# Dense graph attention in blocks of 512 queries in place of 256

## The chip, the cores and the metric

The program runs on one core of one Trainium2 chip. The metric is the device time of one launch, in microseconds (us). The core's engines are named as the profile names them: PE (TensorE matmul), PEld (its weight loads), DVE (VectorE), ACT (ScalarE), POOL (GpSimd) and SP (SyncE, which here only issues DMAs). Each engine takes its own instructions in order; semaphores tie the engines together.

## What is computed

```python
h = relu(layernorm(x))                        # x: 4096 x 256, adj: 4096 x 4096 of zeros and ones
x = x + first_block(h, adj)                   # a graph layer with two masked softmaxes
h = relu(layernorm(x))
for l in range(2):                            # the two attention layers, g0 and g1
    Wh, Ws = split(h @ W_stack[l], 2)         # 4096 x 256 each
    a = softmax(Wh @ Ws.T, axis=-1) * adj     # 4096 x 4096
    h = leaky_relu(a @ Wh + h, 0.01)
out = x + h
```

The change lies in the two attention layers. The first block is the same before and after.

## The kernel before

**Number format.** A float32 operand of a matrix product is split into a high and a low part of a 1-pass type (fp32r). One product is three matmuls, high by high, high by low and low by high (`three_products`, lines 80 to 82).

**A layer has two stages.** Stage a (lines 901 to 1072, names g0a and g1a) reads the 4096 rows in 8 quads of 512, turns them (`vt_hi`, `vt_lo`: features on partitions), and projects them to value rows. The value rows, split in two parts, stay in SBUF as `wh_parts` (32 tiles of 128 rows, both parts: 64 KB of each partition). Stage b (lines 1075 to 1489, names g0b and g1b) is the attention itself.

**Stage b.** Queries go in `BLOCKS` = 16 blocks of `BLOCK` = 256, keys in chunks of `CHUNK` = 4 tiles of 128, so a block has `PER` = 8 chunks and a layer has 128. The scores of a chunk lie with keys on partitions and queries on columns: 4 tiles of 128 x 256, that is 1024 elements of each partition. For one chunk:

- PE `score` (L1413): 4 tiles x 6 matmuls of 256 columns, stationary `vt`, moving `q_block`, into one of three PSUM banks (`score_psum`, two tiles in a bank).
- DVE `join_max` (L1285): a running maximum over the keys, one instruction for each bank. ACT `take_half` (L1240) then copies the bank to the slab in SBUF, and that frees the bank for PE.
- Some steps later: DVE `shift` (L1313) adds the negated maximum, ACT `exponential` (L1246), DVE `weight` (L1323) multiplies by the adjacency and writes `masked_psum`, ACT `high_part` (L1251) and DVE `low_part` (L1330) split the result into `part_hi` and `part_lo`; POOL `add_up` (L1210) sums the unmasked exponentials over the keys.
- PE `weigh` (L1455): 4 tiles x 2 query halves x 3 = 24 matmuls of 256 columns, stationary `part`, moving `wh_parts`, summed in `acc` (queries on partitions) over the whole block.

Once a block: `queries` (12 matmuls of 256 columns, split by `q_high` and `q_low`), `fold_max`, two transposes `turn_max`, `negate_max`, four matmuls `spread`, `sum_fold`, two transposes `turn_sum`, `totals`, `drain` (acc times the inverse sum, plus the residual row, read from `acc` directly), `leak` on DVE, in g1 `add_residual` on POOL, and the store.

**What sets the order.** All engines walk the same steps n = 0, 1, 2, ..., written out by hand. At step n PE scores chunk n and weighs chunk n - `TO_WEIGH`; DVE shifts chunk n - `TO_SHIFT`, weighs by the adjacency and splits chunk n - `TO_SPLIT`. These distances are `PER` + 1, + 2, + 3, that is 9, 10 and 11 steps, because a block's maximum is known only after its last chunk. So a layer has 128 + 11 steps: in the first 11 PE only scores, in the last 11 it only weighs. `SLOTS` = 11 chunks of exponents are held in SBUF, four of them in `early`, a buffer that the next stage also uses for its first rows. SP keeps three chunks of adjacency ahead (`ADJ_SLOTS` = 3).

The order on DVE within a step is: `drain`, `weight`, `join_max` of the second bank of chunk n - 1, `fold_max`, `shift`, `q_low`, `low_part`, `negate_max`, `join_max` of the first bank of chunk n, `totals`, `leak` (lines 1366 to 1391).

Of the kernel before, what the change touches and what calls it, by code (L numbers as in the profile page):

```python
# [14 lines left out]
F32 = mybir.dt.float32  # L15
# [849 lines left out]
def attention_layer(nc, name, ident_r, source, norm, adj_blocks, residual, result, early, opening, following):  # L865
# [20 lines left out]
    with ExitStack() as ctx:  # L886
# [3 lines left out]
        wh_parts = keep.sbuf("wh_parts", [P, T, 2, D], F32R)  # L890
# [3 lines left out]
        adj_in = [keep.sem(f"adj_in{q}") for q in range(ADJ_SLOTS)]  # L894

        def fetch_adj(sp, a):
            b, k = divmod(a, PER)
            sp.dma_start(adj_ring[:, a % ADJ_SLOTS, :, :], adj_blocks[b, :, k * CHUNK:(k + 1) * CHUNK, :]
                         ).then_inc(adj_in[a % ADJ_SLOTS], 16)


        with ExitStack() as inner:
# [6 lines left out]
            w_turned = mem.sbuf("w_turned", [P, 2 * KT, D])  # L909

# [5 lines left out]
            w_hi_made = mem.sem("w_hi_made")  # L916
            w_lo_made = mem.sem("w_lo_made")
# [13 lines left out]
            def wh_to(c, o, high):  # L931
                tiles = BANK // D
                first = c * TURNS + o * tiles
                return wh_parts[:, first:first + tiles, 0 if high else 1, :]

            with nc.Block() as block:
                @block.sync
                def _(sp):
                    for c in range(ROWS, QUADS):
                        sp.wait_ge(v_turned, c - ROWS + 1)  # L940
                        opening.fetch_rows(sp, c)
                    for a in range(ADJ_SLOTS):
                        fetch_adj(sp, a)

                @block.scalar
                def _(act):
# [18 lines left out]
                    def out_high(c):  # L965
                        for o in range(OUTS):
# [15 lines left out]
                def _(dve):  # L982
                    if norm is not None:
# [3 lines left out]
                    dve.tensor_copy(w_hi[:], w_in[:, :, 0:D]).then_inc(w_hi_made, 1)  # L987
                    dve.wait_ge(w_hi_made, 1)
                    dve.tensor_tensor(w_lo[:], w_in[:, :, 0:D], w_hi[:].bitcast(F32), ALU.subtract
                                      ).then_inc(w_lo_made, 1)  # L990
# [28 lines left out]
                def _(pe):  # L1019
# [29 lines left out]
                    def project_quad(c):  # L1049
                        if c == 0:  # L1050
                            pe.wait_ge(w_lo_made, 1)
# [23 lines left out]
        with ExitStack() as inner:  # L1075
# [3 lines left out]
            part_hi = mem.sbuf("part_hi", [P, 2, CHUNK, BLOCK], F32R)  # L1079
            part_lo = mem.sbuf("part_lo", [P, 2, CHUNK, BLOCK], F32R)  # L1080
            q_block = mem.sbuf("q_block", [P, 2, 2, KT, BLOCK], F32R)
            max_wide = mem.sbuf("max_wide", [P, 2, BLOCK])
            max_fold = mem.sbuf("max_fold", [P, BLOCK])
            sum_wide = mem.sbuf("sum_wide", [P, 2, BLOCK])
            sum_fold = mem.sbuf("sum_fold", [P, BLOCK])
# [453 lines left out]
```

## Time and profile before

| | |
|---|---|
| median of 3 runs | 2595.66 us (2595.59 to 2595.88) |
| the profiled execution: time, span of its instructions | 2592.74 us, 2590.9 us |
| PE, PEld, DVE, ACT, POOL busy, share of the span | 96%, 91%, 85%, 65%, 59% |
| stages by time from the span's start | first block to about 925 us, g0a to 967, g0b to 1758, g1a to 1797, g1b to 2591 |
| DMA | 232.52 MB read, 12.58 MB written, 95 GB/s over the span |

A matmul's duration in the profile includes its way through the array, which overlaps the next one: consecutive matmuls stand closer than their durations. What one costs PE in a row of them is the distance between two starts. The durations of the other engines overlap a little in the same way (a DVE instruction of 1.22 us is followed by the next 1.14 us later). "Idle before" is what an engine waited just before an instruction, with the one that ended the wait.

### The profile page before, as it was taken

How to read it: one execution, taken by the hardware profiler on the slowest of the kernel's cores; microseconds unless marked ns; L12 is line 12 of the kernel's file. 1: busy time of each engine (PE TensorE's matmuls, PEld its weight loads, DVE VectorE, ACT ScalarE, POOL GpSimd, SP SyncE). 2: the span in 40 equal slices, each digit the busy share in tenths (PEclk: the TensorE clock that was granted, in tenths of full speed). 3: DMA queues.
4: the chain of work that ended last, by engine and by line, in shares of the span. 5: the costliest groups of instructions: out<-in, count | busy, mean ns of one | idle time of the engine just before them, and what ended most of it. 6: DMA issues, size and time to landing. Idle time of an engine off the chain costs nothing. (4 is left out here: it accounts for less than half of the span.)

```text
span 2590.9 us, 47911 instructions
## 1 busy us (share of the span) xinstructions
PE 2492.9 (96%) x18492; PEld 2359.4 (91%) x18492; DVE 2189.9 (85%) x2917; ACT 1685.0 (65%) x2316; POOL 1523.2 (59%) x932
## 2 busy tenths in 40 slices
PE   6799999999999979999999999988999999999997
PEld 5688888888888869999999999988999999999997
DVE  6899999999999647888888898895888888888888
ACT  5999999999999655555555555553555555555554
POOL 4899999999999702444444444450344444444446
PEclk9899999999999989999999999999999999999999
DMA  3323323233233121333333333242233333333333
GB/s 119 109 92 92 93 93 92 92 92 93 91 92 92 46 72 52 96 97 107 92 102 103 90 104 102 90 147 78 68 105 111 100 101 111 102 99 111 102 100 105
DMA packets 100979, 248.21 MB, mean 96 GB/s; under 512 B 9360, under 2 KB 51088, under 8 KB 100752
## 3 DMA queue, kind: packets, MB, share of 16 engines
q1 hardware_dynamic: 99424, 244.35, 30.7%
q8 instruction: 147, 2.41, 0.4%
q10 hardware_dynamic: 1328, 0.79, 0.1%
q14 instruction: 80, 0.66, 0.1%
HBM read 232.52 MB, written 12.58 MB: 95 GB/s over the span
## 5 line engine op out<-in xcount | busy, mean ns | idle before, releaser
L91 PE MATMUL l0b_acc<-l_h_parts,l0b_turned_hi 128*128 128x512 f32 x1984 | 726.6, 405 | 19.6 <-POOL l0b_turned_lo L614 19.4
L614 POOL TENSOR_TENSOR l0b_turned_lo<-l0b_turned,l0b_turned_hi 128x1024 fp32r<-128x1024 f32 x256 | 614.5, 2418 | 44.2 <-ACT l0b_turned_hi L651 42.4
L92 PE MATMUL l0b_acc<-l_h_parts,l0b_turned_lo 128*128 128x256 f32 x1984 | 558.3, 281 | 0.0
L91 PEld LDWEIGHTS l0b_acc<-l_h_parts,l0b_turned_hi 128*128 128x128 f32 x1984 | 375.9, 189 | 112.6 <-POOL l0b_turned_lo L614 29.7
L92 PEld LDWEIGHTS l0b_acc<-l_h_parts,l0b_turned_lo 128*128 128x128 f32 x1984 | 374.1, 189 | 0.8
L1219 POOL TENSOR_TENSOR g0b_sum_wide<-g0b_sum_wide,g0b_slab 128x512 f32<-128x512 f32 x150 | 194.5, 1297 | 250.3 <-DVE g0b_masked_psum L1327 244.0
L1219 POOL TENSOR_TENSOR g1b_sum_wide<-g1b_sum_wide,g1b_slab 128x512 f32<-128x512 f32 x150 | 196.2, 1308 | 212.4 <-DVE g1b_masked_psum L1327 205.7
L651 ACT CAST l0b_turned_hi<-l0b_turned 128x1024 fp32r<-128x1024 f32 x256 | 267.9, 1046 | 67.0 <-PE l0b_acc L92 50.0
L80 PE MATMUL g0b_acc<-g_wh_parts,g0b_part_hi 128*128 128x256 f32 x1024 | 293.6, 287 | 6.8 <-DVE g0b_part_lo L1333 5.7
L80 PE MATMUL g1b_acc<-g_wh_parts,g1b_part_hi 128*128 128x256 f32 x1024 | 293.6, 287 | 5.6 <-DVE g1b_part_lo L1333 4.5
L80 PE MATMUL g0b_score_psum<-g0b_q_block,g_vt_hi 128*128 128x256 f32 x1024 | 290.3, 284 | 2.5 <-DVE g0b_q_block L1363 1.4
L80 PE MATMUL g1b_score_psum<-g1b_q_block,g_vt_hi 128*128 128x256 f32 x1024 | 290.2, 283 | 2.0 <-DVE g1b_q_block L1363 1.4
L81 PE MATMUL g1b_score_psum<-g1b_q_block,g_vt_hi 128*128 128x256 f32 x1024 | 289.7, 283 | 0.0
L81 PE MATMUL g0b_score_psum<-g0b_q_block,g_vt_hi 128*128 128x256 f32 x1024 | 289.7, 283 | 0.0
L82 PE MATMUL g1b_score_psum<-g1b_q_block,g_vt_lo 128*128 128x256 f32 x1024 | 289.7, 283 | 0.0
L82 PE MATMUL g0b_score_psum<-g0b_q_block,g_vt_lo 128*128 128x256 f32 x1024 | 289.7, 283 | 0.0
L81 PE MATMUL g0b_acc<-g_wh_parts,g0b_part_hi 128*128 128x256 f32 x1024 | 289.7, 283 | 0.0
L81 PE MATMUL g1b_acc<-g_wh_parts,g1b_part_hi 128*128 128x256 f32 x1024 | 289.6, 283 | 0.0
L82 PE MATMUL g0b_acc<-g_wh_parts,g0b_part_lo 128*128 128x256 f32 x1024 | 289.6, 283 | 0.0
L82 PE MATMUL g1b_acc<-g_wh_parts,g1b_part_lo 128*128 128x256 f32 x1024 | 289.6, 283 | 0.0
L1254 ACT CAST g0b_part_hi<-g0b_masked_psum 128x1024 fp32r<-128x1024 f32 x128 | 130.1, 1016 | 232.1 <-PE g0b_acc L82 125.7
L1254 ACT CAST g1b_part_hi<-g1b_masked_psum 128x1024 fp32r<-128x1024 f32 x128 | 130.1, 1016 | 232.1 <-PE g1b_acc L82 125.5
(249 smaller groups left out, 7450.6 us busy)
## 6 DMA issues: line engine op xcount, KB each, us to landing
g_adj_ring<-in_adj_blocks_dram SPq DMA_DIRECT2D x256, 512.0 KB, 3.6
l_adj_ring<-in_adj_quads_dram SPq DMA_DIRECT2D x128, 512.0 KB, 3.6
l0b_x_in<-in_x_dram SPq DMA_DIRECT2D x32, 128.0 KB, 2.4
x_rows<-l0b_x SPq DMA_DIRECT2D x32, 128.0 KB, 2.4
all_early<-x_rows SPq DMA_DIRECT2D x8, 512.0 KB, 4.3
g0b_y<-x_rows SPq DMA_DIRECT2D x16, 256.0 KB, 4.0
v_rows<-g0b_y SPq DMA_DIRECT2D x16, 256.0 KB, 4.4
all_early<-v_rows SPq DMA_DIRECT2D x8, 512.0 KB, 4.4
```

Source lines behind the costliest of these rows:

```text
L80: pe.matmul(out, lhs_hi, rhs_hi, start=first, stop=False)
L81: pe.matmul(out, lhs_hi, rhs_lo, start=False, stop=False)
L82: return pe.matmul(out, lhs_lo, rhs_hi, start=False, stop=last)
L91: pe.matmul(out, lhs_hi, rhs, start=first, stop=False)
L92: return pe.matmul(out[:, width:], lhs_lo, rhs[:, :width], start=False, stop=False)
L614: pool.tensor_tensor(turned_lo[:, m % PART_RING, :, :], turned[:, m % TURN_RING, :, :], turned_hi[:, m % PART_RING, :, :].bitcast(F32), AL ...
L651: act.copy(turned_hi[:, m % PART_RING, :, :], turned[:, m % TURN_RING, :, :]).then_inc(hi_ready, 1)
L1219: pool.tensor_tensor(sum_wide[:], sum_wide[:], half_of(c, e), ALU.add).then_inc(summed, 1)
L1254: act.copy(part_hi[:, c % 2, :, :], masked_psum[:]).then_inc(hi_made, 1)
```

## The change

- **Blocks of 512 queries.** `BLOCK` 256 to 512, `CHUNK` 4 to 2: a chunk is 2 tiles of 128 x 512, the same 1024 elements of each partition. `BLOCKS` 16 to 8, `PER` 8 to 16, still 128 chunks. `TO_SHIFT`, `TO_SPLIT`, `TO_WEIGH` become 17, 18, 19; `SLOTS` 11 to 19. A layer walks 128 + 19 steps, and `ENDS` adds 5 for the last block's end.
- **Products 512 columns wide.** `score` is 2 tiles x 6 matmuls of 512 columns. `weigh` changes sides: value rows are stationary, `part_hi`/`part_lo` move, 2 tiles x 2 feature halves x 3 = 12 matmuls of 512 columns; `acc` then has features on partitions. `queries` is 12 matmuls of 512.
- **The output is turned back.** `copy_out` (ACT) copies `acc` to SBUF, `turn_out` (PE) makes 4 transposes in each of two consecutive steps, `drain` (DVE) takes the inverse sum and the residual behind `shift`, two instructions in each of these steps. `leak` moves from DVE to ACT (Prelu).
- **One ring of three PSUM banks** (`side_psum`) now serves scores, queries, the turned maximum, the turned sum and the turned output, in the order of `turns_of_step`; PE waits for a bank's last use (`wait_for_bank`). `fold_max` and `sum_fold` go, since a tile is 512 columns wide by itself.
- **Value rows streamed.** Stage a stores its value rows to DRAM (`store_wh`, 8 stores of 1 MB, through the buffer that is later `parts`); stage b fetches 512 KB of them for each chunk (`fetch_wh`), ahead of that step's adjacency and after the weighing of the chunk three before. `weight` waits for both (`chunk_in`, 32).

```diff
-    BLOCK = 256
+    BLOCK = BANK
-    CHUNK = 4
+    CHUNK = 2
-    SLOTS = 11
+    SLOTS = PER + 3
...
+            COPY_OUT, TURN_OUT, DRAIN = TURN_SUM + 1, (TURN_SUM + 2, TURN_SUM + 3), TURN_SUM + 4
+            ENDS = STEPS + 5
...
+            def turns_of_step(n):
+                b = block_at(n, Q_AT)
+                if b is not None and b + 1 < BLOCKS:
+                    yield from (("query", KT * (b + 1) + m) for m in range(KT))
+                if n < CHUNKS:
+                    yield "score", CHUNK * n
+                for k in range(2):
+                    b = block_at(n, TURN_OUT[k])
+                    if b is not None:
+                        yield "out", 2 * b + k
+                for kind, offset in (("max", TURN_MAX), ("sum", TURN_SUM)):
+                    b = block_at(n, offset)
+                    if b is not None:
+                        yield kind, b
+                if n < CHUNKS:
+                    yield "score", CHUNK * n + 1
+            def bank(kind, k):
+                return side_psum[:, turn_of[kind, k] % BANKS, :]
...
+                    def store_wh(c):
+                        sp.wait_ge(out_lo_made, OUTS * (c + 1))
+                        wait(sp, wh_stored, 16 * c)
+                        stage = wh_stage[:, (c % 2) * OUTS:(c % 2 + 1) * OUTS, :, :, :].bitcast(F32)
+                        sp.dma_start(wh_dram[:, c, :], stage.rearrange("p o t h d -> p (o t h d)")
+                                     ).then_inc(wh_stored, 16)
...
                     def out_high(c):
+                        wait(act, wh_stored, 16 * (c - 1))
...
+                    def fetch_wh(c):
+                        wait(sp, products, c - ADJ_SLOTS + 1)
+                        sp.dma_start(wh_ring[:, c % ADJ_SLOTS, :, :, :].rearrange("p t h d -> p (t h d)").bitcast(F32),
+                                     wh_by_chunk[:, c % PER, :]).then_inc(chunk_in[c % ADJ_SLOTS], 16)
...
-                        dve.wait_ge(adj_in[c % ADJ_SLOTS], 16 * (c // ADJ_SLOTS + 1))
+                        dve.wait_ge(chunk_in[c % ADJ_SLOTS], 32 * (c // ADJ_SLOTS + 1))
...
+                    def copy_out(b):
+                        act.wait_ge(products, PER * (b + 1))
+                        wait(act, out_turned, 2 * b)
+                        act.copy(turned_out[:], acc[:]).then_inc(out_copied, 1)
+                    def leak(b):
+                        act.wait_ge(scaled, SUBS * (b + 1))
+                        act.activation(y[:], y[:], ACT.Prelu, alpha=SLOPE_1).then_inc(leaky_made, 1)
...
                         if 0 <= n - TO_SHIFT < CHUNKS:
                             shift(n - TO_SHIFT)
+                        for k in range(2):
+                            b = block_at(n, TURN_OUT[k])
+                            if b is not None:
+                                drain(b, k)
...
                         if 0 <= n - TO_SPLIT < CHUNKS:
                             low_part(n - TO_SPLIT)
...
+                        if n < CHUNKS:
+                            join_max(n, 0)
...
+                        if n < CHUNKS:
+                            score(n, 0)
...
+                        if weighing and not late:
+                            weigh(n - TO_WEIGH, 0)
+                        for k in range(2):
+                            b = block_at(n, TURN_OUT[k])
+                            if b is not None:
+                                turn_out(b, k)
...
+                        if n < CHUNKS:
+                            score(n, 1)
...
+                        if weighing:
+                            weigh(n - TO_WEIGH, 1)
```

## Rows read from the trace of the kernel before

**Rows 1.** Windows view, one stretch of g1b: us, busy (x) by engine, PEclk, DMA

```profile
1860.00:2540.00 680.00, 680.00 (x5681) 680.00 (x5680) 596.17 (x703) 356.00 (x465) 322.68 (x254) 1.00 0.34 104
```

**Rows 2.** Timeline of PE, g0b: start us, us, engine, line, instruction

```profile
1300.31 0.28 PE L80 MATMUL g0b_acc<-g_wh_parts,g0b_part_hi 128*128 128x256 f32 x1
1300.43 0.28 PE L81 MATMUL g0b_acc<-g_wh_parts,g0b_part_hi 128*128 128x256 f32 x1
```

**Rows 3.** Chain of waits, g1b: start us, us, what

```profile
1965.80 0.22 PE g1b_side_psum L1433 x2
2014.18 0.22 PE g1b_side_psum L1433 x2
```

**Rows 4.** Timeline of PE, the first block, where 512 and 256 columns alternate

```profile
501.47 0.39 PE L91 MATMUL l0b_acc<-l_h_parts,l0b_turned_hi 128*128 128x512 f32 x1
501.69 0.28 PE L92 MATMUL l0b_acc<-l_h_parts,l0b_turned_lo 128*128 128x256 f32 x1
501.81 0.40 PE L91 MATMUL l0b_acc<-l_h_parts,l0b_turned_hi 128*128 128x512 f32 x1
502.05 0.28 PE L92 MATMUL l0b_acc<-l_h_parts,l0b_turned_lo 128*128 128x256 f32 x1
...
503.22 0.40 PE L91 MATMUL l0b_acc<-l_h_parts,l0b_turned_hi 128*128 128x512 f32 x1
```

**Rows 5.** Timeline of PE, the first block: four transposes in a row

```profile
504.31 0.60 PE L833 MATMUL l0b_means_psum<-all_ident_r,l0b_means 128*128 128x128 f32 x4
```

**Rows 6.** Groups by line and shape, DVE and ACT, g1b: busy us, mean ns, idle before

```profile
L1294 DVE TENSOR_TENSOR g1b_max_wide<-g1b_score_psum,g1b_max_wide 128x512 f32<-128x512 f32 x240 | 164.4, 685 | 50.4 <-PE g1b_score_psum L82 50.2
L1333 DVE TENSOR_TENSOR g1b_part_lo<-g1b_masked_psum,g1b_part_hi 128x1024 fp32r<-128x1024 f32 x128 | 156.1, 1220 | 1.3 <-ACT g1b_part_hi L1254 1.1
L1327 DVE TENSOR_TENSOR g1b_masked_psum<-g1b_slab,g_adj_ring 128x1024 f32<-128x1024 f32 x80 | 98.4, 1230 | 0.5
L1254 ACT CAST g1b_part_hi<-g1b_masked_psum 128x1024 fp32r<-128x1024 f32 x128 | 130.1, 1016 | 232.1 <-PE g1b_acc L82 125.5 <-DVE g1b_masked_psum L1327 106.6
L1244 ACT COPY g1b_slab<-g1b_score_psum 128x512 f32<-128x512 f32 x160 | 94.2, 588 | 70.9 <-DVE g1b_max_wide L1294 52.8 <-DVE g1b_max_wide L1292 18.1
```

**Rows 7.** DMA issues: KB each, median us from issue to landing

```profile
g_adj_ring<-in_adj_blocks_dram SPq DMA_DIRECT2D x256, 512.0 KB, 3.6
```

**Rows 8.** Timeline of DVE, g1b: a block's drain (two instructions)

```profile
2553.89 0.88 DVE L1352 SCALAR_TENSOR_TENSOR g1b_y<-g1b_acc,g1b_inverse,g1b_y 128x256 f32<-128x256 f32 x2 [0.36 <-PE g1b_acc L82]
```

**Rows 9.** Timeline of DVE, g1b: from the turned maximum to the next maximum

```profile
1869.30 0.42 DVE L1305 TENSOR_REDUCE g1b_neg_max<-g1b_side_psum 128x2 f32<-128x256 f32 x1 [0.22 <-PE g1b_side_psum L1433]
1870.04 0.69 DVE L1292 COPY g1b_max_wide<-g1b_score_psum 128x512 f32<-128x512 f32 x1
```

**Rows 10.** Timeline of DVE, the last steps of g1b: the same instruction of two steps

```profile
2562.77 1.24 DVE L1327 TENSOR_TENSOR g1b_masked_psum<-all_early,g_adj_ring 128x1024 f32<-128x1024 f32 x1
2566.45 1.23 DVE L1327 TENSOR_TENSOR g1b_masked_psum<-all_early,g_adj_ring 128x1024 f32<-128x1024 f32 x1
```

**Rows 11.** Timeline, the end of g1b: DVE, POOL and SP

```profile
2585.45 0.88 DVE L1352 SCALAR_TENSOR_TENSOR g1b_y<-g1b_acc,g1b_inverse,g1b_y 128x256 f32<-128x256 f32 x2 [0.86 <-PE g1b_acc L82]
2586.36 0.69 DVE L1358 SCALAR_TENSOR_TENSOR g1b_y<-g1b_y 128x512 f32<-128x512 f32 x1
2587.13 1.26 POOL L1229 TENSOR_TENSOR g1b_y<-g1b_y,g1b_extra_in 128x512 f32<-128x512 f32 x1 [3.70 <-DVE g1b_y L1358]
2588.41 0.38 SPq L1183 DMA_DIRECT2D out_dram<-g1b_y  x1
```

**Rows 12.** Timeline of ACT, stage g0a: value rows of two consecutive quads

```profile
949.25 1.04 ACT L968 CAST g_wh_parts<-g0a_out_psum 128x512 fp32r<-128x512 f32 x2
953.42 1.05 ACT L968 CAST g_wh_parts<-g0a_out_psum 128x512 fp32r<-128x512 f32 x2
```

**Rows 13.** Windows view, the first block's loads: columns as in rows 1

```profile
16.00:20.00 4.00, 3.05 (x25) 3.08 (x26) 3.90 (x17) 4.00 (x8) 3.46 (x2) 0.95 1.06 394
```

More of the change, by code:

```diff
@@ L931, in wh_to @@
             def wh_to(c, o, high):
[L932 to L934 removed]
+                return wh_stage[:, (OUTS * c + o) % STAGES, :, 0 if high else 1, :]
             with nc.Block() as block:
@@ L1256, in q_high @@
                     def q_high(b):
-                        act.wait_ge(q_made, b + 1)
-                        wait(act, score_made, HALVES * (b - 1))
-                        act.copy(q_block[:, b % 2, 0, :, :], q_bank(b)).then_inc(q_hi_made, 1)
+                        for m in range(KT):
+                            act.wait_ge(q_made, KT * b + m + 1)
+                            if m == 0:
+                                wait(act, score_made, CHUNK * PER * (b - 1))
+                            act.copy(q_block[:, b % 2, 0, m, :], bank("query", KT * b + m)).then_inc(q_hi_made, 1)
                     def normalise(b):
@@ L1366, in _ @@
                     q_low(0)
-                    for n in range(STEPS + 1):
-                        turning, drained = block_at(n, TURN_MAX), block_at(n, TURN_SUM + 1)
-                        if drained is not None:
-                            drain(drained)
+                    for n in range(ENDS):
                         if 0 <= n - TO_SPLIT < CHUNKS:
@@ L1447, in turn_sum @@
                     def turn_sum(b):
[L1448 to L1449 removed]
+                        pe.wait_ge(summed, CHUNK * PER * (b + 1))
+                        wait_for_bank("sum", b)
                         for i in range(SUBS):
[L1451 removed]
+                            last = pe.transpose(bank("sum", b)[:, i * P:(i + 1) * P], sum_wide[:, i * P:(i + 1) * P],
@@ L1452, in turn_sum, with turn_out @@
                                                 ident)
                         last.then_inc(sum_turned, 1)
-                    def weigh(c, q):
+                    def turn_out(b, k):
+                        pe.wait_ge(out_copied, b + 1)
+                        wait_for_bank("out", 2 * b + k)
+                        for i in range(SUBS // 2):
+                            here = slice((k * SUBS // 2 + i) * P, (k * SUBS // 2 + i + 1) * P)
+                            for d in range(KT):
+                                last = pe.transpose(bank("out", 2 * b + k)[:, i * D + d * P:i * D + (d + 1) * P],
+                                                    turned_out[:, d, here], ident)
+                        last.then_inc(out_turned, 1)
```

325 lines of the change are left out of this document (163 added, 162 removed).

## The prediction

> **What bounds the kernel now.** I read the windows view first, then PE's timeline at the finest grain, then the chain of waits, and only then the groups of the other engines. In a long stretch of g1b PE is busy 680.00 of 680 us, DVE 596 and ACT 356, at a granted clock of 1.00 [rows 1]: the attention stages are PE's. Busy time doesn't say how fast PE goes, the starts do: matmuls of 256 columns stand 0.12 us apart, in both products [rows 2]. A chunk is 48 of them, 5.76 us. The chain confirms it: a block of 8 chunks takes 2014.18 - 1965.80 = 48.38 us [rows 3], where 384 + 12 matmuls at 0.12 make 47.5 and eight small ones the rest. So what counts is the start-to-start time of a matmul of 512 columns, and every place where PE is made to wait.
>
> **1. Wide products.** The trace has no stream of 512 columns only, but the first block alternates 512 and 256. Four such pairs take 503.22 - 501.81 = 1.41 us, 0.353 a pair, of which the 256 takes 0.12 (502.05 minus 501.81 is 0.24, 501.81 minus 501.69 is 0.12) [rows 4]. So 512 columns cost 0.235: nearly twice 0.12, since the columns and not the instructions cost most. Bounds: below, the shortest distance in these rows, 501.69 - 501.47 = 0.22, with the rounding 0.226; above, twice 0.12 = 0.24. I take 0.235, the steady value of the nearest row. A layer has 6144 + 192 products before and half as many after: 6336 x 0.12 = 760.3 against 3168 x 0.235 = 744.5, a gain of 15.8 us, **31.7 in two layers** (0 to 88.7 by the bounds). A chunk then costs PE 24 x 0.235 = 5.64 us, one quarter (score of one tile, weighing of one tile) 1.41.
>
> The trace puts 512 columns at 0.235 [rows 4]. The Trainium skill (TensorE: Matmul & The Clock Gate, Back-to-back issue gap) gives columns / 2.4 GHz + 2.5 ns for isolated warm matmuls, 0.216 for 512 and 0.109 for 256. The trace agrees with neither, with 0.235 and 0.12; by the page's 0.216 the gain would be 152 in place of 31.7 (an estimate).
>
> **2. Turning the output.** Four transposes in a row take 0.60 us, the last of them some 0.27 of it, so they stand 0.11 apart [rows 5]. 64 a layer: 7.0, **14.0 in both**. The turns of maximum and sum and the spread are as many as before in all.
>
> **3. The bank that turn_out takes.** This is the wait that the change adds. Measure from the start S of a step on PE. score 0 and weigh 0 take until S + 2.82, four transposes end at S + 3.42. DVE stands at `drain` then, because it comes behind `shift`, and shift is long done. `drain` takes 0.88 [rows 8], then `low_part` 1.14 of its 1.22, then `join_max` of score 0 0.69 [rows 6], then ACT's copy 0.59: the bank of score 0 comes free at S + 6.7. The ring has three banks, and in this step score 0, the turned output and score 1 use all three, so the next step's score 0 needs exactly that bank, at S + 5.64 + 0.44 = 6.08. With a weight load that can't be taken early (about 0.1) PE waits 0.77. The next step does the same with the other half. Blocks 0 to 5 meet it (blocks 6 and 7 are turned when no scores are left): 6 x 2 x 0.77 x 2 layers = **18.5**. Bounds: 0, if DVE came to it with a spare bank, and 1.2 each if the clearing chain has one more hand-over (28.8).
>
> The turned maximum takes a bank likewise. From it to the next join DVE took 1870.04 - 1869.30 = 0.74 with 256 columns [rows 9]; 512 need about 1.0. That chain ends at 3.42 + 1.0 + 0.69 + 0.65 = 5.8, before 6.08: nothing. The turned sum has about 0.9 in place of 1.0: nothing. The removed `fold_max`, `sum_fold` and DVE's `leak` (on ACT now, 356 of 680 busy [rows 1]) were beside PE's work: nothing, with DVE at 4 x 1.14 or 0.60 for each 1024 or 512 elements, about 4.6 of 5.64 us a step.
>
> **4. Streaming.** 512 KB land in 3.6 us [rows 7]. The value rows of chunk n - 17 are sent for when the weighing of step n - 1 ends, S, and `weight` of that chunk wants them in DVE's step n + 1, from S + 3.8 on if it is to be early, but PE needs DVE's results of that step only at S + 11.3 (the second bank of chunk n, after `weight`, `join_max` and ACT's split and copy, 2.9 us). So they may take 8 us to land, 6 in a step that turns the output. The adjacency is issued behind them on the same queue. DMA doubles from 104 GB/s at a 0.34 share [rows 1]. I take nothing; DVE's slack of a microsecond a step and almost a step between DVE and PE are the cover. Without that cover each microsecond past 8 would cost half of one a step. ACT's `high_part` also waits for the chunk two before, S; that is 1.2 us into the step and covered alike.
>
> **5. Longer way in and out.** On the way out a step is paced by DVE: 2566.45 - 2562.77 = 3.68 us [rows 10], since weight, shift, ACT's split and low_part follow each other. PE's share of it is 2.82, so each of 8 more steps costs 0.85: **13.6 in both layers**. On the way in PE alone counts. At its end the first block's maximum, spread and first shift come while a step lasts only 2.82: by the durations above the bank waits sum to about 3.4 us a layer against 1 before: **5**.
>
> **6. The end of a layer.** Before: drain 0.88, leak 0.69, in g1 the residual 1.26, the store [rows 11]. After: a copy of 1024 elements 1.02 with 0.2 of hand-over, transposes 0.65, four drains 1.76, a leak of 1024 on ACT 1.07, a residual of 1024 at 2.5, a store twice as long (0.8 more, estimated from 256 KB against 512). That is 5.2 more in g1 and 4.0 in g0; `sum_fold` saves 0.7 in each: **7.8**.
>
> **7. Stage a.** Quads follow each other by 953.42 - 949.25 = 4.17 us [rows 12]. The stores add 1 MB to each quad's 0.5 MB of rows: 1.5 MB in 4.17 us is 377 GB/s, and the first block's loads showed 394 with the queues full (share 1.06) [rows 13]. `out_high` waits for the store two quads earlier. I take 3 us a layer, **6** (0 to 15).
>
> **Sum:** -31.7 + 14.0 + 18.5 + 13.6 + 5 + 7.8 + 6 = +33.2. The profiled execution took 2592.74, which gives 2625.9; the median of the runs stands 2.9 higher at 2595.66, so **2629 us**, 1.3% slower. 0.2%, about 5 us, is what a measurement of this kernel can tell from no change.
>
> **Rivals.**
>
> *A. The wide products run at the short distance.* 512 columns at 0.226 [rows 4] save 88.7 instead of 31.7: 2572 us, faster. For it: transposes of half the columns stand 0.11 apart, nearly as far as 256 columns (0.12) [rows 2, 5], so at 256 the weight load may hold PE back, and PEld is busy as long as PE [rows 1]; 512 columns hide it. Against it: in the first block that load is hidden too, and there 0.235 is what repeats. It decides alone: at 0.2297 the gain equals the losses. Going further, with no loss beyond the columns themselves, 0.22 as printed would save 126.7 and end at 2534. The Trainium skill's rule named in part 1 (0.216) would end at 2508, an estimate; no row here shows that distance.
>
> *B. The bank wait does not come,* since DVE and ACT run further ahead than I place them: 2610 us, still slower.
>
> *C. The streamed rows land late.* With two transfers of 512 KB in each 5.64 us they would have to take 9 us instead of 3.6; then a step becomes (9 + 2.9) / 2 = 5.95, and 111 full steps in two layers cost 0.31 x 222 = 69 us more: 2698. Against it: 186 GB/s is half of what rows 13 show.
>
> *D. Stage a and the way out cost twice what I took:* 19.6 more, 2649, inside the forecast's range.
>
> **Chances.** Forecast with D, 0.52 (2610 to 2655); A 0.30 (0.22 near 2572, 0.08 below 2550); B 0.12; C 0.06. Faster by over 0.2%: all of A, 0.30. Within: 0.08, from B with products a little faster than 0.235 (0.231 and no bank wait gives 2585 to 2610). Slower: the rest, 0.62. The range leaves out C and the far part of A and reaches from 2560 to 2660; the likeliest case alone is 2610 to 2655.
>
> **What would show it.** PE's starts in g0b and g1b 0.235 apart (A: 0.226 or less). A step of 16 in a block repeating after about 97.3 us (95.7 of work and 1.5 of waiting). A wait of 0.7 to 0.8 us on PE, ended by ACT's copy, in the score that follows each turn_out, 24 times. DVE waiting about a microsecond a step for the value rows, with PE not waiting. DVE steps of 3.68 us for 19 steps at each layer's end. The prediction is wrong if PE's starts are below 0.23, or if PE waits for `part_lo` in the full steps (C).

## The result and the profile after

The changed kernel takes 2607.18 us (median of 4 runs, 2606.61 to 2611.72) where the kernel before takes 2595.77 beside it: a ratio of 1.0049, 95% interval [1.0037, 1.0061], so 0.5% slower. The profiled execution took 2606.61 us, 13.9 more than that of before. The forecast, 2629, had the direction right and was 22 us too high; behind these 22 us stand two larger errors of opposite sign.

The phases of a layer, read from PE's and SP's instructions in the timelines (the last score and the last weighing by their ends, all else by starts), show how little of the change's movement is left in the total:

| us, g0 and g1 | before | after |
|---|---|---|
| stage a: the first rows that the stage itself sends for, to the first rows of the next stage sent for | 41.3, 32.9 | 48.6, 44.3 |
| first query to first score | 3.1, 3.1 | 4.4, 5.7 |
| way in: first score to first weighing | 36.8, 36.0 | 62.5, 62.6 |
| full steps: first weighing to last score | 704.4, 704.5 | 634.1, 633.6 |
| way out: last score to last weighing | 45.0, 44.8 | 79.7, 80.0 |
| last weighing to the issue of the last store | 1.7, 3.1 | 4.7, 7.1 |

From the first score to the last store both layers together gained 12 us; stage a lost 18.7 and the queries 4.0. The other 3 us of the profiled difference lie outside the rows: the landing of each layer's last store (0.9 and 0.8 us more) and the first block, which the change doesn't touch (1.3 more in this execution).

First the full steps. The windows view of such a stretch of g1b (columns as in [rows 1]):

```profile
1880.00:2514.00 634.00, 626.60 (x2818) 515.45 (x2818) 541.98 (x610) 357.89 (x460) 292.32 (x224) 1.00 0.61 195
```

PE is still the bound, but idle for 7.4 us, where [rows 1] had none. Weight loads (the second pair) are busy 515 of 634 us, and were busy the whole stretch before. The timeline of PE in g1b answers to [rows 2]:

```profile
2089.18 0.39 PE L80 MATMUL g1b_side_psum<-g1b_q_block,g_vt_hi 128*128 128x512 f32 x1
2089.40 0.39 PE L81 MATMUL g1b_side_psum<-g1b_q_block,g_vt_hi 128*128 128x512 f32 x1
2089.63 0.39 PE L82 MATMUL g1b_side_psum<-g1b_q_block,g_vt_lo 128*128 128x512 f32 x1
2089.86 0.39 PE L80 MATMUL g1b_acc<-g_parts,g1b_wh_ring 128*128 128x512 f32 x1
2090.08 0.39 PE L81 MATMUL g1b_acc<-g_parts,g1b_wh_ring 128*128 128x512 f32 x1
2090.31 0.39 PE L82 MATMUL g1b_acc<-g_parts,g1b_wh_ring 128*128 128x512 f32 x1
2090.54 0.39 PE L80 MATMUL g1b_acc<-g_parts,g1b_wh_ring 128*128 128x512 f32 x1
```

Six products take 2090.54 - 2089.18 = 1.36 us: **0.227 us each**, not the 0.235 of [rows 4]. The chain of waits repeats every 94.46 us a block, where [rows 3] had 48.38 for half the queries, and the forecast 97.3:

```profile
2073.74 1.13 DVE g_parts L1372
...
2168.20 1.13 DVE g_parts L1372
```

Then the waits. Four lines of the list of waits (engine, line, who ended the wait, us in total, times, longest) bear on the forecast; the first, second and last have no counterpart before:

```profile
DVE g1b_masked_psum L1366 <- DMA g1b_wh_ring<-wh_rows: 57.6, 55, 2.2
ACT g_parts L981 <- DMA wh_rows<-g_parts: 21.5, 8, 5.7
PE g1b_acc L80 <- issue: 15.7, 14, 2.7
PE g1b_side_psum L80 <- ACT g1b_slab L1271: 8.9, 14, 1.0
```

The first is DVE's `weight` standing for value rows, the third PE on the way out, where DVE sets the pace. The last is the bank wait that the forecast described: 10 of its 14 lie in the full steps, and with two more that are ended by the copy into another buffer they make the 12 that were foretold and all of PE's 7.4 us; the other four lie on the way in. The timeline shows it step by step, in DVE's, ACT's and PE's rows of one step of g1b:

```profile
2078.99 0.60 PE L1505 MATMUL g1b_side_psum<-all_ident_r,g1b_turned_out 128*128 128x128 f32 x4
...
2079.63 0.88 DVE L1393 SCALAR_TENSOR_TENSOR g1b_y<-g1b_side_psum,g1b_inverse,g1b_y 128x256 f32<-128x256 f32 x2 [1.31 <-PE g1b_side_psum L1505]
...
2080.42 1.22 DVE L1372 TENSOR_TENSOR g_parts<-g1b_masked_psum,g_parts 128x1024 fp32r<-128x1024 f32 x1
...
2081.55 0.68 DVE L1341 TENSOR_TENSOR g1b_max_wide<-g1b_side_psum,g1b_max_wide 128x512 f32<-128x512 f32 x1
...
2081.95 0.39 PE L82 MATMUL g1b_acc<-g_parts,g1b_wh_ring 128*128 128x512 f32 x1
...
2082.27 0.58 ACT L1271 COPY g1b_slab<-g1b_side_psum 128x512 f32<-128x512 f32 x1 [2.85 <-DVE g1b_max_wide L1341]
...
2082.91 0.50 PE L80 MATMUL g1b_side_psum<-g1b_q_block,g_vt_hi 128*128 128x512 f32 x1 [0.57 <-ACT g1b_slab L1271]
```

DVE stood idle 1.31 us for the turned output, then drain, low_part, join and ACT's copy follow each other, and the next score starts 2082.91 - 2081.95 = 0.96 us after the product ahead of it, in place of 0.227.

The second wait of the list is stage a's: ACT's out_high standing for a store. SP's and ACT's timelines of g0a:

```profile
953.80 0.33 SPq L944 DMA_DIRECT2D wh_rows<-g_parts  x1
954.17 2.40 SPq L899 DMA_DIRECT2D g_adj_ring<-in_adj_blocks_dram  x3
958.76 16.27 SPq L944 DMA_DIRECT2D wh_rows<-g_parts  x4
975.43 0.37 SPq L1195 DMA_DIRECT2D g0b_y<-x_rows  x1
```

```profile
958.72 1.07 ACT L981 CAST g_parts<-g0a_out_psum 128x512 fp32r<-128x512 f32 x2 [1.01 <-DMA wh_rows<-g_parts]
...
966.42 1.07 ACT L981 CAST g_parts<-g0a_out_psum 128x512 fp32r<-128x512 f32 x2 [5.71 <-DMA wh_rows<-g_parts]
```

The store issued at 958.76, behind three adjacency loads of 512 KB, is waited for until 966.42, 7.7 us; quads come at 958.72 and 966.42, where [rows 12] had 4.17 between two. After that wait the granted clock is 0.50 in the window from 969 to 972 us (the 1.2 GHz level).

### The profile page after: what moved, and what is told of

Its sections match the earlier page's. It is cut to its first block and busy times, and to the rows that moved or that the text cites. A ratio compares the mean times of both kernels' runs of the same rounds, so it can differ in the third digit from the quotient of the medians.

```text
span 2604.6 us, 35453 instructions
## 1 busy us (share of the span) xinstructions
PE 2450.7 (94%) x12284; PEld 2042.1 (78%) x12284; DVE 2123.9 (82%) x2773; ACT 1724.9 (66%) x2348; POOL 1491.6 (57%) x892
## 5 line engine op out<-in xcount | busy, mean ns | idle before, releaser
L614 POOL TENSOR_TENSOR l0b_turned_lo<-l0b_turned,l0b_turned_hi 128x1024 fp32r<-128x1024 f32 x256 | 614.5, 2418 | 45.3 <-ACT l0b_turned_hi L651 43.4
L1251 POOL TENSOR_TENSOR g0b_sum_wide<-g0b_sum_wide,g0b_slab 128x512 f32<-128x512 f32 x194 | 251.3, 1295 | 275.3 <-DVE g0b_masked_psum L1366 267.5
L1251 POOL TENSOR_TENSOR g1b_sum_wide<-g1b_sum_wide,g1b_slab 128x512 f32<-128x512 f32 x194 | 253.0, 1304 | 247.4 <-DVE g1b_masked_psum L1366 239.1
L1283 ACT CAST g_parts<-g1b_masked_psum 128x1024 fp32r<-128x1024 f32 x128 | 130.2, 1017 | 162.1 <-DVE g1b_masked_psum L1366 132.4
L1283 ACT CAST g_parts<-g0b_masked_psum 128x1024 fp32r<-128x1024 f32 x128 | 130.2, 1017 | 158.8 <-DVE g0b_masked_psum L1366 114.1
L80 PE MATMUL g1b_acc<-g_parts,g1b_wh_ring 128*128 128x512 f32 x512 | 202.4, 395 | 17.0 <-issue 15.7
L80 PE MATMUL g0b_acc<-g_parts,g0b_wh_ring 128*128 128x512 f32 x512 | 202.3, 395 | 16.2 <-issue 15.0
L80 PE MATMUL g0b_side_psum<-g0b_q_block,g_vt_hi 128*128 128x512 f32 x512 | 203.9, 398 | 11.3 <-ACT g0b_slab L1271 8.6
L80 PE MATMUL g1b_side_psum<-g1b_q_block,g_vt_hi 128*128 128x512 f32 x512 | 203.6, 398 | 11.5 <-ACT g1b_slab L1271 8.9
L82 PE MATMUL g0b_acc<-g_parts,g0b_wh_ring 128*128 128x512 f32 x512 | 200.3, 391 | 0.0
L81 PE MATMUL g0b_acc<-g_parts,g0b_wh_ring 128*128 128x512 f32 x512 | 200.2, 391 | 0.0
L82 PE MATMUL g1b_acc<-g_parts,g1b_wh_ring 128*128 128x512 f32 x512 | 200.1, 391 | 0.0
L81 PE MATMUL g1b_acc<-g_parts,g1b_wh_ring 128*128 128x512 f32 x512 | 199.9, 390 | 0.0
L82 PE MATMUL g1b_side_psum<-g1b_q_block,g_vt_lo 128*128 128x512 f32 x512 | 199.7, 390 | 0.0
L81 PE MATMUL g0b_side_psum<-g0b_q_block,g_vt_hi 128*128 128x512 f32 x512 | 199.6, 390 | 0.0
L82 PE MATMUL g0b_side_psum<-g0b_q_block,g_vt_lo 128*128 128x512 f32 x512 | 199.6, 390 | 0.0
L81 PE MATMUL g1b_side_psum<-g1b_q_block,g_vt_hi 128*128 128x512 f32 x512 | 199.4, 389 | 0.0
```

The costliest lines, as they stand in the source:

```text
L80: pe.matmul(out, lhs_hi, rhs_hi, start=first, stop=False)
L81: pe.matmul(out, lhs_hi, rhs_lo, start=False, stop=False)
L82: return pe.matmul(out, lhs_lo, rhs_hi, start=False, stop=last)
L614: pool.tensor_tensor(turned_lo[:, m % PART_RING, :, :], turned[:, m % TURN_RING, :, :], turned_hi[:, m % PART_RING, :, :].bitcast(F32), AL ...
L1251: pool.tensor_tensor(sum_wide[:], sum_wide[:], tile_of(c, e), ALU.add).then_inc(summed, 1)
L1283: act.copy(part_hi[:, c % 2, :, :], masked_psum[:]).then_inc(hi_made, 1)
```

## The experiments

The theory after this reading had four parts: the products cost 82 us less and not 32; the bank wait is drain's place on DVE; the way out is longer because DVE waits for rows that only PE needs; stage a is longer because of the order of its stores. The runs below take these parts one by one, then follow up what was missed. Ratios are to the kernel before, run beside them; the changed kernel is 1.0049, 0.001 is 2.6 us, and differences to the changed kernel are taken from the ratios. Their intervals reach 3 to 4 us to either side, so a difference under about 5 us is not clear of noise by the times alone.

**Drain moved to the end of DVE's step.**

```diff
                             shift(n - TO_SHIFT)
-                        for k in range(2):
-                            b = block_at(n, TURN_OUT[k])
-                            if b is not None:
-                                drain(b, k)
...
                         if n < CHUNKS:
                             join_max(n, 0)
+                        for k in range(2):
+                            b = block_at(n, TURN_OUT[k])
+                            if b is not None:
+                                drain(b, k)
```

> Only DVE's drain of the turned output is moved, from behind shift to behind the join of score 0. Theory: the changed kernel's PE waits 14 times a layer, 0.65 us each, for the bank of score 0, because the join and ACT's copy of that tile queue behind drain on DVE. With drain last, those waits go: the group PE side_psum <- ACT slab L1271 falls from 8.9 us a layer to under 1, and the profiled execution from 2606.6 to about 2588 us (28 x 0.65 = 18 less). Rival: DVE has no room in such a step (about 5.5 us of work in 6.1), and the wait only moves, to PE waiting for part_lo or for the bank of the turned output: 2603 to 2607 us.

Measured: 2585.63 us, ratio 0.9962 [0.9947, 0.9977]: 22.6 us less than the changed kernel and faster than the kernel before. The full steps fell to 623.1 and 622.6 us, 11.0 in each layer. The group of PE's first score products (busy us, mean ns, idle before and who ended most of it), from the pages of the changed kernel and of this run, and then this run's windows row of the full steps:

```profile
L80 PE MATMUL g1b_side_psum<-g1b_q_block,g_vt_hi 128*128 128x512 f32 x512 | 203.6, 398 | 11.5 <-ACT g1b_slab L1271 8.9
```

```profile
L80 PE MATMUL g1b_side_psum<-g1b_q_block,g_vt_hi 128*128 128x512 f32 x512 | 202.5, 395 | 4.1 <-ACT g1b_slab L1271 2.6
```

```profile
1872.00:2494.00 622.00, 622.00 (x2814) 515.95 (x2813) 541.00 (x609) 356.24 (x458) 295.28 (x223) 1.00 0.62 199
```

The 2.6 us that remain are three waits on the way in; in the full steps (the windows row) PE has no idle time left. The theory holds, the rival is out. Twelve turns a layer lie in the full steps, so each cost 11.0 / 12 = 0.92 us. The time lies 2.4 us under the 2588 that was expected.

**Adjacency loads behind stage a's stores.**

```diff
-                    for a in range(ADJ_SLOTS):
-                        fetch_adj(sp, a)
                     for c in range(QUADS - ROWS - 1, QUADS):
                         store_wh(c)
+                    for a in range(ADJ_SLOTS):
+                        fetch_adj(sp, a)
```

> Only the three adjacency loads ahead of the attention are moved on SP's queue, from in front of the last four stores of stage a to behind them. Theory: ACT's out_high waits for stores (21.5 us in g1a and g0a together with 5.7 the longest) that stand behind these loads, PE idles, and its clock falls after it. Then stage a falls from 48.6 and 44.3 us (first rows fetched to the first rows of the output stage) to about 43 and 37, the longest wait of out_high on a store to under 3 us, and the time from 2606.6 to 2595 to 2600 us. Rival: the stores of 1 MB each are slow by themselves, 4.9 us each: the waits stay within 2 us and the time at 2604 to 2608 us.

Measured: 2605.61 us, ratio 1.0039 [1.0024, 1.0054], no change clear of noise: the expectation missed, and the time lies in the range of its rival. SP's timeline of g0a:

```profile
955.15 16.74 SPq L944 DMA_DIRECT2D wh_rows<-g_parts  x5
971.94 2.41 SPq L899 DMA_DIRECT2D g_adj_ring<-in_adj_blocks_dram  x3
974.74 0.38 SPq L1195 DMA_DIRECT2D g0b_y<-x_rows  x1
```

PE's last output product now ended at 967.44 in place of 973.34, and out_high's longest wait for a store fell from 5.7 to 3.5 us (17.3 in all, from 21.5), so part of the wait in the middle was indeed the loads' doing. Stage a itself took 46.5 and 41.6 us, 2.1 and 2.7 less, for the next stage still began at 974.74 (975.43 before): the starts of the five stores stand 3.8 to 4.8 us apart, because each `store_wh` waits for the landing of the one before, and the loads now stand behind them. The stage ends with SP's queue, not with PE. That was a part of the change that neither the forecast nor this theory had seen, and it gave the two runs on stores further down.

**Semaphores of their own.**

```diff
+        wh_in = opening.rows_in
...
-                                     wh_by_chunk[:, c % PER, :]).then_inc(chunk_in[c % ADJ_SLOTS], 16)
+                                     wh_by_chunk[:, c % PER, :]).then_inc(wh_in[c % ADJ_SLOTS], 16)
...
-                        dve.wait_ge(chunk_in[c % ADJ_SLOTS], 32 * (c // ADJ_SLOTS + 1))
+                        dve.wait_ge(chunk_in[c % ADJ_SLOTS], 16 * (c // ADJ_SLOTS + 1))
...
-                            pe.wait_ge(chunk_in[c % ADJ_SLOTS], 32 * (c // ADJ_SLOTS + 1))
+                            pe.wait_ge(wh_in[c % ADJ_SLOTS], 16 * (len(range(c % ADJ_SLOTS, QUADS, ADJ_SLOTS)) + c // ADJ_SLOTS + 1))
```

> Only the semaphores change: DVE's weight waits for the adjacency alone, PE's weigh for the value rows alone; transfers and their order stay. Theory: on the way out (last score to last weighing, 79.7 and 80.0 us a layer) DVE stands for value rows that only PE needs, two steps later; without that wait the steps come down to DVE's 3.7 us: 70 to 73 us a layer, 14 to 20 us less in all, 2588 to 2593 us, and the group DVE masked_psum <- DMA wh_ring (58 us a layer) is gone. Rival: the value rows themselves come late, since each is sent for only when the slot three chunks back is weighed; then PE's weigh waits for them instead, the way out stays at 77 us or more and the time at 2602 to 2608 us.

Measured: 2602.08 us, ratio 1.0023 [1.0012, 1.0035], 6.7 us less than the changed kernel. The way out is 77.2 and 74.2 us: DVE's wait is gone, and the gain about half of what was expected (8.3 us by the phases, 6.7 by the ratio, where 14 to 20 stood). The time lies at the edge of the rival's range, but the rival's mechanism did not come: PE waited for value rows once, 1.5 us. DVE's `weight` on the way out of g1b, first in the changed kernel, then here:

```profile
2561.36 1.72 DVE L1366 TENSOR_TENSOR g1b_masked_psum<-g1b_slab,g_adj_ring 128x1024 f32<-128x1024 f32 x1 [0.99 <-DMA g1b_wh_ring<-wh_rows]
2565.51 1.35 DVE L1366 TENSOR_TENSOR g1b_masked_psum<-g1b_slab,g_adj_ring 128x1024 f32<-128x1024 f32 x1
2571.33 1.23 DVE L1366 TENSOR_TENSOR g1b_masked_psum<-g1b_slab,g_adj_ring 128x1024 f32<-128x1024 f32 x1 [2.15 <-DMA g1b_wh_ring<-wh_rows]
```

```profile
2553.89 1.23 DVE L1367 TENSOR_TENSOR g1b_masked_psum<-g1b_slab,g_adj_ring 128x1024 f32<-128x1024 f32 x1
2557.56 1.23 DVE L1367 TENSOR_TENSOR g1b_masked_psum<-g1b_slab,g_adj_ring 128x1024 f32<-128x1024 f32 x1
2561.24 1.23 DVE L1367 TENSOR_TENSOR g1b_masked_psum<-g1b_slab,g_adj_ring 128x1024 f32<-128x1024 f32 x1
```

Steps of 4.2 and 5.8 us become steps of 3.67 and 3.68, the figure of [rows 10]. The rest of the 74 us lies in the nine earlier steps: five of them are 4.3 to 5.9 long, and these steps hold the turns and drains of the last two blocks, which had not been counted in the expectation.

**No streaming at all.**

```diff
-                        c = n - TO_WEIGH - 1 + ADJ_SLOTS
-                        if ADJ_SLOTS <= c < CHUNKS:
-                            fetch_wh(c)
...
-                        dve.wait_ge(chunk_in[c % ADJ_SLOTS], 32 * (c // ADJ_SLOTS + 1))
+                        dve.wait_ge(chunk_in[c % ADJ_SLOTS], 16 * (c // ADJ_SLOTS + 2))
...
-                            pe.wait_ge(chunk_in[c % ADJ_SLOTS], 32 * (c // ADJ_SLOTS + 1))
+                            pe.wait_ge(chunk_in[c % ADJ_SLOTS], 16 * (c // ADJ_SLOTS + 2))
```

> The changed kernel fetches value rows for the first three chunks of a layer only and weighs all 128 chunks with these three slots: 125 transfers of 512 KB a layer are left out, and the output is therefore another one. All other work, the adjacency loads and every product stay. This measures what streaming costs, which the forecast put at nothing. Theory: nothing in the full steps (middle of a layer 634 us as before) and only on the way out, where DVE waits for value rows: 79.8 us a layer fall to 73 to 75, what the run with own signals reached at its best; 10 to 14 us in all, 2593 to 2597 us. Rival 1, it costs nothing on the way out either, the steps there are DVE's own: 2604 to 2607 us. Rival 2, the doubled traffic costs in the full steps too (adjacency landing late, drains waiting for their rows): the middle falls below 630 us a layer and the time below 2588 us.

Measured: 2598.43 us, ratio 1.0019 [1.0009, 1.0030], 1.4 us over the expected range. The full steps stay at 633.7 and 633.6 us, the way out is 77.1 and 74.1: to a tenth of a microsecond that of the run with own semaphores. So the price of streaming in stage b was the shared semaphore on the way out: 159.7 us in the changed kernel against 151.2, 8.4 before rounding. In the four runs that left the way out alone it took 159.1 to 163.1 us for both layers, so this figure is good to a few us. Both rivals are out: the traffic by itself costs PE nothing, at nearly twice the DMA share of [rows 1].

**Products cut in halves.**

```diff
+def three_in_halves(pe, out, lhs, rhs, first, last):
...
+    for k, (left, right) in enumerate(((lhs_hi, rhs_hi), (lhs_hi, rhs_lo), (lhs_lo, rhs_hi))):
+        for h in range(2):
+            cols = slice(h * BANK // 2, (h + 1) * BANK // 2)
+            done = pe.matmul(out[:, cols], left, right[:, cols], start=first and k + h == 0,
+                             stop=last and k + h == 3)
+    return done
...
-                                last = three_products(pe, bank("query", KT * b + m),
+                                last = three_in_halves(pe, bank("query", KT * b + m),
```

`score` and `weigh` call it likewise.

> Every product of 512 columns in the attention (queries, scores, weighing) is issued as two products of 256 columns with the same weights, loaded twice; blocks, streaming, output and order stay as in the changed kernel. This isolates what the wide product is worth. Theory: 256 columns stand 0.12 us apart and 512 columns 0.227, so 6336 products a layer at 0.12 against 3168 at 0.227 cost 41.2 us a layer, 82 in all; with the bank waits a little shorter in the longer steps, 2675 to 2690 us. Rival, the size the prediction gave: 0.235 against 0.24 a pair, 32 us in all: 2630 to 2640 us.

Measured: 2679.87 us, ratio 1.0324 [1.0308, 1.0339], 71.4 us more than the changed kernel. The full steps rose by 31.5 and 31.9 us, the way in by 2.8 each, and the way out, which DVE paces, hardly (81.7 and 79.5). The theory holds: the change gains by the width of its products, and more than twice what the forecast gave it. `weigh` keeps its changed sides in this run, so the gain is not theirs.

**512 and 256 columns in turn.**

```diff
+def three_mixed(pe, out, lhs, rhs, first, last):
...
+    half = BANK // 2
+    pe.matmul(out, lhs_hi, rhs_hi, start=first, stop=False)
+    pe.matmul(out[:, 0:half], lhs_hi, rhs_lo[:, 0:half], start=False, stop=False)
+    pe.matmul(out, lhs_lo, rhs_hi, start=False, stop=False)
+    return pe.matmul(out[:, half:], lhs_hi, rhs_lo[:, half:], start=False, stop=last)
```

Queries, `score` and `weigh` call it in place of `three_products`.

> One of the three products of each triple in the attention is cut into two of 256 columns, ordered so that 512, 256, 512, 256 columns alternate as in the first block; all else as in the changed kernel. The forecast's 0.235 us for 512 columns was read from the first block's alternation. Theory: 0.235 belongs to the alternation, in which a 512 column product is followed by a 256 column one, and not to 512 columns: starts then stand 0.235 and 0.118 apart here too, a triple 0.706 us in place of 0.681, 1056 triples a layer, all but the last 20 chunks on the path: about 45 us more, 2645 to 2655 us. Rival: 0.235 belongs to the first block (its operands, its banks): here 512 columns stay 0.227 and 256 columns 0.12, a triple 0.694: 2625 to 2635 us.

Measured: 2649.71 us (2 runs), ratio 1.0213 [1.0192, 1.0233], 42.6 us more than the changed kernel. PE's timeline in g1b, and the weight loads of three of these products:

```profile
2089.42 0.40 PE L89 MATMUL g1b_side_psum<-g1b_q_block,g_vt_hi 128*128 128x512 f32 x1
2089.66 0.28 PE L90 MATMUL g1b_side_psum<-g1b_q_block,g_vt_hi 128*128 128x256 f32 x1
2089.78 0.40 PE L91 MATMUL g1b_side_psum<-g1b_q_block,g_vt_lo 128*128 128x512 f32 x1
2090.02 0.28 PE L92 MATMUL g1b_side_psum<-g1b_q_block,g_vt_hi 128*128 128x256 f32 x1
2090.13 0.40 PE L89 MATMUL g1b_side_psum<-g1b_q_block,g_vt_hi 128*128 128x512 f32 x1
```

```profile
2089.43 0.19 PEld L90 LDWEIGHTS g1b_side_psum<-g1b_q_block,g_vt_hi 128*128 128x128 f32 x1
2089.67 0.19 PEld L91 LDWEIGHTS g1b_side_psum<-g1b_q_block,g_vt_lo 128*128 128x128 f32 x1
2089.79 0.19 PEld L92 LDWEIGHTS g1b_side_psum<-g1b_q_block,g_vt_hi 128*128 128x128 f32 x1
```

The triple takes 2090.13 - 2089.42 = 0.71 us and the distances are those of [rows 4], 0.24 after 512 columns and 0.12 after 256. So 0.235 was no property of 512 columns: it is the distance from a product of 512 to one of 256. Among their own kind 512 columns stand 0.227 apart. The rival (0.694 a triple) is out. A product's weight load starts with the product ahead of it, and its record lasts 0.19 us behind either width.

**Stores that overlap; and the adjacency loads in the stage after.** The first run drops SP's wait for the store before and lets the stores signal two semaphores in turn; the second also moves the loads.

```diff
-        wh_stored = keep.sem("wh_stored")
+        stored = (keep.sem("wh_stored"), 0), (opening.w_in_sem, 16)
...
                         sp.wait_ge(out_lo_made, OUTS * (c + 1))
-                        wait(sp, wh_stored, 16 * c)
...
-                                     ).then_inc(wh_stored, 16)
+                                     ).then_inc(stored[c % 2][0], 16)
...
-                        wait(act, wh_stored, 16 * (c - 1))
+                        if c > 1:
+                            wait(act, stored[c % 2][0], stored[c % 2][1] + 16 * (c // 2))
```

The second run's further edit:

```diff
-                    for a in range(ADJ_SLOTS):
-                        fetch_adj(sp, a)
                     for c in range(QUADS - ROWS - 1, QUADS):
                         store_wh(c)
...
                     load_rows(0)
+                    for a in range(ADJ_SLOTS):
+                        fetch_adj(sp, a)
```

> In stage a SP no longer waits for the landing of one store before it issues the next; stores signal two semaphores in turn, and out_high still waits for the store two quads back. The adjacency loads keep their place. Theory: stage a is stretched because the eight stores of 1 MB go one after another, 3.9 us each at best and 7.7 behind the adjacency loads, and the stage can't end before the last is issued. Overlapping, they take stage a from 48.6 and 44.3 us to about 45 and 40, and the time from 2607 to 2597 to 2601 us. Rival: the transfers already take what the DMA engines give (8 MB of stores, 4 MB of rows and 1.5 MB of adjacency a layer): stage a within 1 us of before, 2605 to 2608 us.

> As the run with overlapping stores, and the three adjacency loads are moved out of stage a to the head of SP's queue in the stage that follows, behind its first rows. Theory: both delays of stage a are gone; g0a takes 42 to 43 us and g1a 36 to 38 (41.3 and 32.9 in the kernel before), 2592 to 2597 us. Rival: as with the adjacency loads merely behind the stores, what PE gains the end of the stage gives back, because the last stores are still to be moved: 2600 to 2606 us.

Measured: overlap alone 2602.68 us, ratio 1.0033 [1.0022, 1.0043], stage a 47.4 and 41.2 us: a smaller gain than the theory gave it (its time is between the two ranges), and out_high still waits up to 4.8 us for a store behind the loads. With both 2591.91 us, ratio 0.9990 [0.9981, 0.9999], stage a 41.3 and 35.5 us, against 41.3 and 32.9 in the kernel before: the theory holds, with stage a and the time (by 0.1 us) just below its ranges. SP's timeline of g0a with both:

```profile
957.51 12.03 SPq L943 DMA_DIRECT2D wh_rows<-g_parts  x4
969.93 0.37 SPq L1193 DMA_DIRECT2D g0b_y<-x_rows  x1
970.35 2.44 SPq L899 DMA_DIRECT2D g_adj_ring<-in_adj_blocks_dram  x3
```

Four stores in 12.03 us, 3.5 to 4.2 from one to the next, now follow PE's quads, and the stage ends with them; out_high still waits 7.8 us for stores in both layers, 1.9 at the longest. The loads behind the stores gave 2.6 us, the overlap alone 4.2, overlap with the loads in the next stage 15.3: with one delay left, it still set the stage's end. Moving the loads into the next stage without the overlap was not run, so how the 15.3 divide is open.

**All together.**

> Four edits together: drain behind the join of score 0, DVE waiting for the adjacency alone and PE for the value rows alone, overlapping stores, adjacency loads in the stage after. Theory: they lie on different stretches (full steps, way out, stage a), so the gains add: 21.5 and 5 as measured and 10 to 15 for stage a from 2607: 2566 to 2572 us, faster than both kernels. Rival: they overlap, since the way out is paced by DVE and the stage's start by the landing of the stores: 2575 to 2583 us.

Measured: 2562.75 us (2561.96 to 2563.40), ratio 0.9877 [0.9860, 0.9893], faster than both kernels, by 1.2% and 1.7%, and 3.3 us under the expected range. The gains add: 22.6 + 6.7 + 15.3 = 44.6 us, and 1.0049 - 0.9877 is 44.6; with 3 to 4 us of uncertainty in each ratio, that they agree to the tenth is luck. The page's first rows:

```profile
span 2561.3 us, 35441 instructions
...
PE 2440.7 (95%) x12284; PEld 2041.3 (80%) x12284; DVE 2134.6 (83%) x2773; ACT 1713.2 (67%) x2348; POOL 1503.6 (59%) x892
```

## Why the prediction was wrong in size and right in sign

In the order of its steps, with what each measured, us in both layers. The products of a phase are counted in the trace and priced at 0.12 and 0.227; what a phase gained or lost beyond them is the other rows.

| step | forecast | measured | from |
|---|---|---|---|
| 1 wide products | -31.7 | -82.4 | 6336 x 0.12 - 3168 x 0.227 a layer |
| 2 turned output | 14.0 | 8.5 | full steps beyond products, drain moved, less before |
| 3 bank of turn_out | 18.5 | 22.0 | full steps, drain moved |
| 4 streaming | 0 | 8.4 | way out, without streaming |
| 5 way out | 13.6 | 20.0 | 151.2 - 89.8, less its products' 41.4 |
| 5 way in | 5 | 7.0 | 52.3, less its products' 45.3 |
| 6 end of a layer | 7.8 | 8.7 | phases 7.0, landing of the last stores 1.7 |
| 7 stage a | 6 | 18.7 | phases |
| the first query | none | 1.4 | 4.0 by the phases, less 24 products wider by 0.107 |
| sum | 33.2 | 12.3 | with the first block's 1.3: 13.6, as the two spans differ |

Step 1 was 50.7 us off to one side, the other rows together 29.8 to the other. **That the sign came right is luck:** the costs of the forecast, 64.9 us, do not outweigh the 82.4 that the products saved (the sum would be -17.5, a faster kernel); it took costs of 94.7, which the forecast had not seen.

**Step 1 failed, in the price of one product.** "I take 0.235, the steady value of the nearest row" took the distance from 512 to 256 columns for that of 512 columns among their own. Measured is 0.227, and the forecast's own sign of being wrong, starts below 0.23, came. Its bounds were right (0.226 was the lower one), and rival A had this term: 0.227 lies at its figure. What the rival lacked is that the other terms were larger too, so it ended 35 us too low.

A's reason, the weight load, is not shown. For it: a load lasts 0.19 us in the records, longer than the 0.12 between products of 256 columns and shorter than 0.227. Against it: in the run with alternating widths the distance behind a product of 256, with whose start the next load starts, is no longer than 0.12; what is longer there is the distance behind 512, into which 0.19 would fit. A fixed cost of whatever origin meets both widths as well: 0.120 and 0.227 give 0.107 for 256 columns and 0.013 a product (an estimate from these two distances), and half as many products save 3168 x 0.013, 41 us a layer.

The Trainium skill (Perfetto Trace Analysis, Identifying the Most-Contended Engine) says that TensorE's headroom is judged by the share of its peak rate and by the busy share of weight loads, and not by that of matmuls. The traces agree as far as they go: weight loads fell from 680 of 680 us to 515 of 634, while matmuls stand at 680 of 680 and 627 of 634 and hardly show a difference. The Trainium skill (TensorE: Matmul & The Clock Gate, Back-to-back issue gap) says that in a stream of weight loads and matmuls both set the spacing, which no run here separates; its figure for such a stream at 512 columns, 131 ns, does not agree with the 227 measured.

**Step 2** counted all 64 transposes of a layer; eight fall on the way out and eight behind it, and 16 of the small products that were there before left the full steps for the longer ways in and out.

**Step 3 was right** in place, number and order: 12 waits a layer in the full steps, on the bank of score 0, through drain, low_part, join and copy. Each cost 0.92 where 0.77 stood: PE's 7.4 us of idle time are 0.62 a wait, which puts the next start 0.62 + 0.39 - 0.227 = 0.78 late, and the first product after the wait takes 0.33 to the next in place of 0.227 (2082.91 to 2083.24 in the timeline), 0.10 more.

**Step 4 failed on the way out alone.** Its argument, that PE needs a chunk's rows long after DVE's step, holds for the full steps: DVE waited there as foretold (part of the 57.6 us), PE did not, and taking the transfers away changed nothing. But the cover it named, "DVE's slack of a microsecond a step", is gone where DVE sets the pace, and step 5 had said that it does so on the way out. The two steps were not laid side by side. Rival C, rows late in the full steps, did not come.

**Step 5** had its 3.68 us right, and its difference to PE's share too small since that share is 2.72 and not 2.82: 8 x 0.96 x 2 is 15.4. In the other eleven steps PE's products became 0.16 shorter, which a way out that DVE paces doesn't pass on: 3.4 more, 18.8 of 20.0. On the way in PE's bank waits are 2.7 us a layer where before had 1.0 and 0.4, 4.0 in both; six more small products a layer are 1.3; the remaining 1.7 of 7.0 are open.

**Step 7 failed in its mechanism.** It asked whether the bytes of stores and rows fit (377 GB/s against 394), and they nearly do: with the same stores and rows stage a took 41.3 and 35.5 us once the stores overlapped and the adjacency loads stood in the next stage, a cost of 2.7 and not 6. The other 16 of the 18.7 were order: stores waiting for each other on SP, and behind three loads that the stage after needs. The lines were in the diff: `wait(sp, wh_stored, 16 * c)` in front of each store and `fetch_adj` in front of the last four. The forecast counted the queue's bytes and not its waits, though it had asked so of every step. Rival D (twice the cost of stage a and of the way out) came nearest to what happened there. In g1 the first queries also run partly at the lower clock: the granted clock of g1's first query is 0.72 in the windows view from 1812 to 1818 us, behind a stretch in which PE waited for the stores.

Rival B, no bank wait, was wrong, though its 2610 us is the nearest figure of all: a total that fits says nothing of its parts.

## What to carry to other kernels

Take the price of an instruction from a stream of its own kind; in an alternation the distance belongs to the pair, and 256 columns at 0.12 say little of 512 until both stand in streams of their own. A semaphore that counts two transfers makes each of their consumers wait for both, and an order that costs nothing where one engine has slack costs in full on the stretch where that engine sets the pace. When a step is moved onto a queue, list what each issue waits for and what stands in front of it, before counting bytes.

## What was not expected of the hardware

- Two products of 256 columns take 0.240 us and one of 512 takes 0.227, but one of 512 followed by one of 256 takes 0.353, more than 0.227 + 0.12. The excess lies behind the 512 columns (0.235), and the distance behind the 256 is 0.118; the reason is open.
- Stores of 1 MB that wait for each other start 5.0 us apart beside the row loads of stage a, 3.9 apart behind them, and one took 7.7 behind three loads of 512 KB.
- After 2.1 us in which PE was idle between two stages, the first products of g0's first query in the run with both store edits stand 0.43 us apart (970.97, 971.40) at a granted clock of 0.63 from 969 to 972 us (the 1.2 GHz level for most of it); it had been 1.00 from 966 to 969. In the kernel after, whose PE was idle as long before g0's first query, they stand 0.23 apart at 1.00 from 975 to 978, and the clock had been lower from 966 to 975 (0.67, 0.50, 0.69). What tells the two apart is open.
- Raising the DMA share of the full steps from 0.34 to 0.61 cost PE nothing.
